# Moving a pair's modulated products one step later in an attention kernel

**Profiler page.** One profiled execution on the slowest core, in us unless ns is written; L12 is line 12 of the kernel. 1 busy time (PEld: TensorE's weight loads), 2 busy tenths in 40 slices (PEclk: granted clock), 3 DMA queues, 4 the chain that ended last, 5 costly groups with the idle time before them and its releaser, 6 DMA issues.

```text
span 336.8 us, 7899 instructions; the slowest of 8 cores (329.1 to 336.8 us)
## 1 busy us (share of the span) xinstructions
PE 306.5 (91%) x2934; PEld 266.7 (79%) x2934; DVE 270.1 (80%) x847; ACT 181.4 (54%) x700; POOL 130.3 (39%) x119
## 2 busy tenths in 40 slices
PE   7897998997899699999999699999999997987996
PEld 6885796785797589887988689797988796775786
DVE  0729797998799977898789956998789966898663
ACT  2635976694437743396419723495329631755320
POOL 2000055236690529241842239051933182165010
PEclk9997999997999999999999799999999996897999
DMA  6999046953896857591796686682858095700103
GB/s 171 313 312 305 30 68 225 235 148 87 241 180 188 248 136 173 187 272 54 147 244 122 209 190 170 162 248 108 195 171 232 27 261 165 176 0 1 64 2 125
DMA packets 22902, 55.50 MB, mean 165 GB/s; under 512 B 2336, under 2 KB 5280, under 8 KB 20688
## 3 DMA queue, kind: packets, MB, share of 16 engines
q1 hardware_dynamic: 22864, 55.00, 60.0%
HBM read 36.09 MB, written 18.91 MB: 163 GB/s over the span
## 4 chain that ended last, share of the span: by engine, by line
PE 41%; DVE 28%; DMA 19%; issue 5%; SPq 2%; POOL 2%; ACT 1%; DVEq 0%
DVE S L762 11%; DMA pT<-p_blocks 9%; DMA p_blocks<-pB 8%; DVE S L751 6%; PE att L1036 5%; PE B L1036 4%; PE att L1037 4%; PE att L1038 4%; PE B L1037 4%; PE B L1038 4%; PE A L1036 3%; DVE pB L779 3%; PE A L1038 3%; PE A L1037 3%; PE B L1126 3%
## 5 line engine op out<-in xcount | busy, mean ns | idle before, releaser
L564 ACT ACTIVATE S<-S,nmax 128x129 f32<-128x129 f32 x256 | 99.3, 392 | 59.1 <-DVE nmax L762 59.1
L468 POOL TENSOR_TENSOR S<-S,rz 128x512 f32<-128x512 f32 x62 | 72.9, 1205 | 77.2 <-DVE rz L770 77.2
L762 DVE CUSTOM_DVE_ANT_0 S<-S,maskb 128x129 f32<-128x129 f32 x256 | 79.9, 376 | 3.0 <-issue 0.2
L1036 PE MATMUL att<-xT_hi,w_hi 128*128 128x256 f32 x168 | 48.9, 291 | 0.0
L564 ACT ACTIVATION_READ_ACCUMULATOR S<-S,nmax 128x1 f32 x256 | 48.5, 189 | 0.0
L1037 PE MATMUL att<-xT_lo,w_hi 128*128 128x256 f32 x168 | 48.2, 287 | 0.0
L1038 PE MATMUL att<-xT_hi,w_lo 128*128 128x256 f32 x168 | 48.1, 286 | 0.0
L751 DVE TENSOR_TENSOR S<-att,causal_scale 128x1032 f32<-128x1032 f32 x32 | 39.2, 1226 | 3.0 <-issue 2.0
L449 POOL TENSOR_TENSOR yx<-xb,ysc 128x512 f32<-128x512 f32 x14 | 14.6, 1040 | 54.0 <-DVE xb L802 53.9
L1036 PEld LDWEIGHTS att<-xT_hi,w_hi 128*128 128x128 f32 x168 | 32.9, 196 | 1.4 <-issue 1.2
L1036 PE MATMUL A<-yx_hi,l_hi 128*128 128x256 f32 x112 | 32.0, 286 | 1.8 <-DVE yx_lo L712 1.8
(11 more groups left out here) (170 smaller groups left out, 756.5 us busy)
## 6 DMA issues: line engine op xcount, KB each, us to landing
p_blocks<-pB SPq DMA_DIRECT2D x14, 1024.0 KB, 6.1
pT<-p_blocks SPq DMA_DIRECT2D x56, 256.0 KB, 6.0
xin<-in_x SPq DMA_DIRECT2D x8, 512.0 KB, 9.4
vrow<-v_rows SPq DMA_DIRECT2D x8, 512.0 KB, 7.7
xT<-in_xt SPq DMA_DIRECT2D x7, 512.0 KB, 9.8
out<-xb SPq DMA_DIRECT2D x7, 512.0 KB, 10.2
S<-in_wqkv SPq DMA_DIRECT2D x4, 512.0 KB, 8.2
pT<-in_ukT SPq DMA_DIRECT2D x1, 1024.0 KB, 12.1
```

The source lines that it names most:

```text
L468: nc.gpsimd.tensor_tensor(s, s, rz[:, b, heads].unsqueeze(2).to_broadcast([P, HC, P]), ALU.mult).then_inc(norm_done, 1)
L564: last = nc.scalar.activation(S[b][:, h, :], S[b][:, h, :], ACT.Exp, bias=nmax[:, b, h:h + 1], scale=-1.0, accum_out=zsum[:, b, h:h + 1])
L762: last = nc.vector.tensor_tensor_reduce(out=S[b][:, h, :], in0=S[b][:, h, :], in1=maskb[:, p.slot, b, :], scale=1.0, scalar=HIGHEST, op0=A ...
L1036: nc.tensor.matmul(out_ap, l_h, r_h, start=(first and i == 0), stop=False)
```

**Starting point.**

- time, median of 2 runs: 348.11 us (339.06 and 357.17)
- time of the profiled execution: 338.58 us
- its span, slowest core (4): 336.8 us; the cores 329.1 to 336.8
- PE busy: 306.5 us, 91%
- DVE busy: 270.1 us, 80%
- ACT busy: 181.4 us, 54%
- POOL busy: 130.3 us, 39%
- chain that ended last: PE 41%, DVE 28%, DMA 19%, issue 5%

**Task.**

```python
# L0: causal attention with one image key and value ahead of the words, 16 heads of 32
qkv = word @ c_attn_w + c_attn_b;  q, k_word, v_word = split(qkv)
k = concat([image @ uk_w.T + uk_b, k_word]);  v = concat([image @ uv_w.T + uv_b, v_word])
attn = softmax(where(causal, q @ k.T / sqrt(32), -10000) + mask)
x = x + (attn @ v) @ c_proj_w + c_proj_b
# L1: a weight modulated by y (cond_1024) and demodulated
w = weight * y[:, None, :] / sqrt(512)
w = w * rsqrt(sum(w * w, axis=2) + 1e-8)
x = x + (w @ x.reshape(b, 512, 128)).reshape(x.shape)
```

**Patch.** The first pair's modulated products are computed in the third step, in the PSUM banks of the scores (`late`), and no longer at the end of the second. The first pair's attended values are kept in the buffers of yx, so that the third pair's queries can be kept in `aT_hi` and `aT_lo` before them. The staging buffer `wp_st` serves as a second `pB` from the second step on. TensorE, VectorE and ScalarE get orders of their own for the second and third steps, and GpSimd normalizes the second pair's second batch ahead of scaling by y.

```diff
-        pB = [sb("pB", [P, 4, H, HD])] * 2
+        pB = [sb("pB", [P, 4, H, HD]), wp_st[:].rearrange("p c (a q) -> p (c a q)", q=HD).rearrange(
+            "p (j h q) -> p j h q", j=4, h=H)]
...
+        def blocks(p, b):
+            return pB[b if p.k else 0]
         def attended(p):
+            if p.k == 0:
+                return [t[:].rearrange("p c b t -> p b c t") for t in (yx_hi, yx_lo)]
...
# GpSimd, step
+                if p.k == 2:
+                    refine_demod_root()
...
+                if p.k == 1:
+                    normalize(p, 1, range(NC))
+                    floor_mask(p.at(1))
                 if back:
                     scale_y(p.at(-1), 0)
...
-                if ahead:
+                if ahead and p.k != 1:
                     normalize(p, 1, range(NC))
-                    if p.k == 1:
-                        refine_demod_root()
...
# ScalarE
+                if p.k == 2:
+                    keep_k_hi(p.at(1), 0)
+                    keep_aT_hi(p.at(-1), 0)
                 exps(p, 2)
...
+            def finish_second_step(p):
+                exps(p, 3)
+                keep_aT_hi(p.at(-1), 0)
+                keep_k_hi(p.at(1), 1)
+                keep_q_hi(p.at(1), 0)
+                keep_q_hi(p.at(1), 1)
+                keep_aT_hi(p.at(-1), 1)
+                act.wait_ge(dn_step, 1)
+                nc.scalar.activation(dn_r, dn_u, ACT.Sqrt).then_inc(dn_root, 1)
+                keep_yx_hi(p.at(-1), 0)
+                keep_yx_hi(p.at(-1), 1)
...
# VectorE, transpose_blocks
-                if b:
-                    dve.wait_ge(p_sent[0], p.count(16, 16))
-                elif p.k:
-                    dve.wait_ge(p_sent[1], p.count(16, 0))
+                if b and p.k == 0:
+                    dve.wait_ge(p_sent[0], 16)
+                if p.k:
+                    dve.wait_ge(p_sent[b], p.count(16, 0))
+                if b == 0 and p.k == 1:
+                    dve.wait_ge(p_sent[1], 16)
# VectorE, second_step, its end
                 keep_k_lo(p.at(1), 1)
-                keep_stage_lo(l_hi, l_lo, l_stage, l_hi_done, l_lo_done)
+                keep_q_lo(p.at(1), 0)
+                transpose_blocks(p, 0)
+                keep_q_lo(p.at(1), 1)
                 keep_aT_lo(p.at(-1), 1)
-                transpose_blocks(p, 0)
                 first_residual(p.at(-1), 0)
                 first_residual(p.at(-1), 1)
-                keep_yx_lo(p.at(-1), 0)
-                keep_yx_lo(p.at(-1), 1)
+            def third_step(p):
+                keep_scores(p, 0)
+                row_max(p, 0)
+                keep_scores(p, 1)
+                transpose_blocks(p.at(-1), 1)
+                keep_scores(p, 2)
+                row_max(p, 1)
+                keep_scores(p, 3)
                 invert_demod_root()
-                keep_q_lo(p.at(1), 0)
-                keep_q_lo(p.at(1), 1)
-                transpose_blocks(p, 1)
+                keep_stage_lo(l_hi, l_lo, l_stage, l_hi_done, l_lo_done)
+                keep_yx_lo(p.at(-2), 0)
+                keep_yx_lo(p.at(-2), 1)
+                keep_k_lo(p.at(1), 0)
+                keep_aT_lo(p.at(-1), 0)
+                row_max(p, 2)
+                invert_sum(p, 0)
+                keep_v(p, 0)
+                keep_v(p, 1)
+                row_max(p, 3)
                 dve.wait_ge(dn_newton, 4)
-                demodulate(p.at(-1), A)
+                demodulate(p.at(-2), late)
+                keep_aT_lo(p.at(-1), 1)
+                finish_step(p)
...
# TensorE, project_k
-                if p.k > 2:
+                if p.k > 2 + (half == 0):
                     pe.wait_ge(out_done, p.at(-3).count(2, 2))
# TensorE
+            def second_step(p):
+                scores_and_v(p, (8, 8, 8, 0))
+                project_k(p.at(1), 0)
+                pe.wait_ge(dn_step, 1)
+                attend(p.at(-1), 0)
+                pe.wait_ge(s_kept, p.count(8, 8))
+                project_k(p.at(1), 1)
+                project_q(p.at(1), 0)
+                project_q(p.at(1), 1)
+                pe.wait_ge(v_kept, p.count(2, 2))
+                attend(p.at(-1), 1)
+                pe.wait_ge(wp_lo_done, 2)
+                for b in range(2):
+                    project_out(p.at(-1), b)
+            def third_step(p):
+                scores_and_v(p, (4, 14, 6, 0))
+                project_k(p.at(1), 0)
+                attend(p.at(-1), 0)
+                pe.wait_ge(s_kept, p.count(8, 8))
+                pe.wait_ge(l_lo_done, 2)
+                modulated(p.at(-2), late)
+                pe.wait_ge(v_kept, p.count(2, 2))
+                attend(p.at(-1), 1)
+                for b in range(2):
+                    project_out(p.at(-1), b)
+                project_k(p.at(1), 1)
+                project_q(p.at(1), 0)
+                project_q(p.at(1), 1)
+                pe.wait_ge(klo_done, p.at(1).count(2, 1))
+                modulated(p.at(-1), A)
```

More of the change, by code:

```diff
@@ L156, in build @@
         flat_S = [t[:].rearrange("p h k -> p (h k)")[:, 0:NC * E] for t in S]
-        flat_pB = [t[:].rearrange("p j h q -> p (j h q)") for t in pB]
         flat_pT = [t[:].rearrange("p j h q -> p (j h q)") for t in pT]
@@ L361, in place_p @@
                     sp.wait_ge(p_placed[b], p.count(64, 0))
-                sp.dma_start(pblocks[b], pB[b][:].rearrange("p j h q -> p j (h q)")).then_inc(p_sent[b], 16)
+                sp.dma_start(pblocks[b], blocks(p, b)[:].rearrange("p j h q -> p j (h q)")).then_inc(p_sent[b], 16)
             def take_p(p, b):
@@ L521, in step @@
                     floor_mask(p.at(1))
-                if ahead:
+                if ahead and p.k != 1:
                     normalize(p, 1, range(NC))
-                    if p.k == 1:
-                        refine_demod_root()
-                    if back:
-                        floor_mask(p.at(1))
-                        add_bias(p)
+                if ahead and p.k > 1:
+                    floor_mask(p.at(1))
+                if ahead and back:
+                    add_bias(p)
             run_pairs(step)
@@ L653, in step @@
                     return
+                if p.k == 2:
+                    keep_k_hi(p.at(1), 0)
+                    keep_aT_hi(p.at(-1), 0)
                 exps(p, 2)
+                if p.k != 2:
+                    keep_k_hi(p.at(1), 0)
                 if p.k == 1:
[L656 to L660, removed]
+                    return finish_second_step(p)
+                if p.k != 2:
+                    keep_aT_hi(p.at(-1), 0)
                 keep_aT_hi(p.at(-1), 1)
-                if p.k > 1:
-                    exps(p, 3)
-                    keep_k_hi(p.at(1), 1)
+                exps(p, 3)
+                keep_k_hi(p.at(1), 1)
                 keep_yx_hi(p.at(-1), 0)
                 keep_yx_hi(p.at(-1), 1)
[L667 to L670, removed]
                 keep_q_hi(p.at(1), 0)
                 keep_q_hi(p.at(1), 1)
+            def finish_second_step(p):
+                exps(p, 3)
+                keep_aT_hi(p.at(-1), 0)
+                keep_k_hi(p.at(1), 1)
+                keep_q_hi(p.at(1), 0)
[5 more added lines that the diff above has]
+                keep_yx_hi(p.at(-1), 1)
             def keep_aT_hi(p, b):
@@ L774, in transpose_blocks @@
                 dve.wait_ge(norm_done, p.count(8, 4 * b + 4))
-                if b:
-                    dve.wait_ge(p_sent[0], p.count(16, 16))
-                elif p.k:
-                    dve.wait_ge(p_sent[1], p.count(16, 0))
-                nc.vector.transpose(pB[b][:].rearrange("p j h q -> p h j q"), S[b][:, :, 0:P]).then_inc(blocks_done, 1)
+                if b and p.k == 0:
[4 more added lines that the diff above has]
+                    dve.wait_ge(p_sent[1], 16)
+                nc.vector.transpose(blocks(p, b)[:].rearrange("p j h q -> p h j q"), S[b][:, :, 0:P]).then_inc(blocks_done, 1)
             def normalize_last(p, c):
@@ L969, in step @@
                     return second_step(p)
+                if p.k == 2:
+                    return third_step(p)
                 if not ahead:
@@ L984, in step, with finish_step @@
                 keep_k_lo(p.at(1), 0)
+                finish_step(p)
+            def finish_step(p):
                 transpose_blocks(p, 0)
@@ L1268, in step @@
                     return last_step(p)
+                if p.k == 1:
+                    return second_step(p)
+                if p.k == 2:
+                    return third_step(p)
                 scores_and_v(p, (8, 8, 8, 0))
                 project_k(p.at(1), 0)
-                if p.k == 1:
-                    pe.wait_ge(dn_step, 1)
                 attend(p.at(-1), 0)
                 pe.wait_ge(s_kept, p.count(8, 8))
-                if p.k == 1:
-                    project_k(p.at(1), 1)
-                    project_q(p.at(1), 0)
                 pe.wait_ge(v_kept, p.count(2, 2))
                 attend(p.at(-1), 1)
[L1280 to L1283, removed]
```

(6 more changed lines are left out.)

**Forecast.** TensorE was taken as the busiest engine, with idle time to win. Gains of 2.9 + 1.6 + about half of 2.5, less 1 us, made some 5 us: from the undisturbed 339 us to 334 us, range 329 to 340 us.

**Outcome.** Slower: a run takes 2.0% more time than it did.

| | before | after |
|---|---|---|
| time, median | 338.43 us (10 runs) | 343.79 us (11 runs) |
| profiled execution, its time | 338.58 us | 344.43 us |
| its span, slowest core | 336.8 us | 342.6 us |
| median span of the eight cores | 333.7 us | 337.8 us |

The changed kernel is slower: the ratio is 1.0196, 95% interval 1.0152 to 1.0240, so whether by more than 2% stays open. The medians take in every run and the ratio the undisturbed ones alone, so it differs from their quotient, 1.0158, and one of the two runs known before the prediction, 357.17 us, was disturbed.

What follows compares the result with a forecast made beforehand.

Steps and rivals of the forecast that it cites:

- the wait for the blocks: Before the second attention: Q's moved second half, 24 matmuls or 2.9 us, should fill TensorE's longer wait for blocks from DRAM.
- the two waits: TensorE's waits for blocks from DRAM, 5.5 us together: the longer 3.0 us, the other, behind the normalization, 2.5 us.
- less 1 us that third-step VectorE work gives back: Third step: the VectorE work moved there was counted as costing 1 us of the gain.
- half of a 2.5 us wait: Wait behind normalization, transpose and two transfers: VectorE's and GpSimd's orders and the second buffer should win about half of 2.5 us.
- The 1.6 us for the clock: Between 75 and 90 us TensorE's granted clock was 0.89; Q should hold it up and win about 1.6 us.
- The rival that I named: Third step: 9 to 10 us more VectorE work bounds it, TensorE waits again, ending at 341 us; no separate chance given.

**Why the prediction was wrong.**

**The main cause.** The prediction was 334 us, some 5 us faster; measured were 343.79 us against 338.43 us, slower by 2.0% in the ratio (1.0196). The changed order starts the third step 7.5 us earlier, onto two GpSimd operations of 2.4 us each that read SBUF. VectorE's maxima over the rows of the scores, which have both inputs in SBUF, didn't run beside them: the first two took 2.00 and 2.48 us instead of 0.28 us, and the eight 5.7 us instead of 2.7 us before. TensorE can write no further scores until VectorE has copied the last ones out of PSUM, and waited up to 2.7 us for that copy. With only these two GpSimd operations moved, the changed kernel took 1.0013 of the time before (0.9967 to 1.0058) instead of 1.0196. With only these two put onto the maxima in the kernel before, it took 1.0089 (1.0044 to 1.0133).

**What the prediction said of the second step was right in direction and too large.** It took 2.9 us, the length of the part of the query product that moves, as won by filling the wait for the blocks. The second step lost 7.6 us, of which 5.8 us are the modulated products that merely moved: 1.8 us were won. It also had the two waits the wrong way round: on the core that it read, the second step's was 2.5 us and the third's, behind the normalization, 3.0 us. Over the eight cores the second step's wait was 0 to 2.8 us, 1.7 us in the mean, so there were no 2.9 us to fill. It went on every core, but each now waits 2.3 us for VectorE between the two output projections, where before four of them waited for the attended values (1.1 to 3.7 us).

**The step that failed is the price of VectorE's and GpSimd's orders: "less 1 us that third-step VectorE work gives back".** By its terms the third step would have grown by some 5.5 us: 5.8 us of moved products, this 1 us more, and half of a 2.5 us wait less. It grew by 10.5 us, so 4.7 us were given back beyond the products. I had priced only instructions that move. The row maxima keep their place at the head of the step; what changed is what GpSimd does at their time. With its two operations moved away, TensorE's wait for the score copies fell from 3.0 to 0.3 us and the third step from 49.6 to 46.2 us. The page before had a hint: the mean of a row maximum is 376 ns, and unhindered ones took 280 ns.

**The 1.6 us for the clock had the wrong sign.** I took the idle time as filled, so that the clock would stay up. In the profiled executions the time at half clock in the second and third steps, summed over the cores, rose from 34 to 72 us, with 17 and 14 us of it in the second and 17 and 58 us in the third. On core 2 the clock fell for 3.4 us at 99 us, right after TensorE's 2.7 us wait (95.7 to 98.4 us), on core 0 for 10.2 us from 100 us and again for 6.8 us. Cores with 3.4 us of it in the third step took 49.4 to 49.5 us for it, core 0, with 17.1 us, took 55.5 us. As the time is that of the slowest core, the median's 2.9 us became more: the last core reached the fourth step 8.5 us later, and the slowest span grew by 5.8 us in the profiled executions. That such waits bring the clock down is borne out by the kernel before with them put in (65 us) and the changed kernel with them taken out (44 us), and over the whole kernel in all executions by 119 to 123 us before, 152 us with them put in, 190 us after and 148 us with them taken out; what it costs alone was not measured.

**The rival that I named had the right engine and the wrong reason.** The prediction's way to no gain or worse said that 9 to 10 us of added VectorE work, with the transpose inside the scores, bounds the third step, ending at 341 us. With the transpose taken out of the third step that step stayed at 49.8 us, against 49.6 us, and with GpSimd's operations moved too it was 46.1 us against 46.2 us: VectorE waited 2.24 us for TensorE in the transpose's place.

**Where the expected gain went, once the clash is gone.** Then the third step takes 46.2 us, which one core's parts make up to within 0.3 us: 35.4 us of a usual step, 5.8 us of moved products, 1.7 us of half clock and 3.6 us of waits, 2.1 us of them ahead of the modulated products for VectorE's split of their input, which stands behind the split of the modulating weights. With the latter taken back into the second step too, the ratio was 1.0004 (0.9960 to 1.0049), and TensorE waited for the next in line, the transfer of the blocks, for 2.4 us. Which wait is then last differs between the cores; how to win the 2% that the filled waits seemed to hold stayed open.

The Trainium skill, page "SBUF — State Buffer", section "Who interferes with whom", says that a VectorE instruction with two SBUF inputs contends with a GpSimd instruction that reads SBUF; its section "Summary: rules for kernel authors" says that the second one to issue is blocked until the first finishes. By that rule, the row maximum (S and maskb in SBUF) should end just behind GpSimd's operation, and the trace agrees: on one core they ran from 91.52 us for 2.00 us against from 90.98 us for 2.38 us, and from 93.45 us for 2.48 us against from 93.31 us for 2.47 us.

**What to carry to other kernels.**

When a change makes a stage start earlier, look at what every other engine does at the new time, not only at what the edit moves: here 7.5 us of shift laid two GpSimd operations that nothing was meant to change on VectorE ones at the head of the step, and cost more than the edit won. Put GpSimd's elementwise work beside VectorE work that isn't held by it (here the block transpose, 2.3 us either way), and let it wait on a semaphore for that place. Taking work off the busiest engine of a step wins nothing where that work lies under another engine's; read which wait ends last, and expect the next one behind it.

**What the runs showed of the hardware.**

- Between the row maxima and GpSimd's tensor_tensor the hold is for a whole operation, not a share of speed: a 0.28 us instruction became 2.00 to 2.48 us, and GpSimd's own operation stayed at 2.38 to 2.47 us.
- Two other VectorE instructions weren't slower beside GpSimd. In the changed kernel with GpSimd's two operations moved, the block transpose, with one input, took 2.30 us with the 2.41 us split beside it (from 95.93 and 96.16 us); with GpSimd idle, in the changed kernel itself, it took 2.29 us. The score copy, one of whose two inputs is in PSUM, took 1.23 us beside that split and beside the scaling by y, as it does otherwise.
- The waits lay on every core, with maxima of 5.3 to 5.7 us, but the drops of the clock after them were unequal: the eight cores had 3.4 to 17.1 us at half clock in the same step of one execution. So the same 3 us on every core can cost the slowest core more than the median one.
